# Graph attention: edge weights as pairs of f16 halves, three f16 products for one fp32

### What is the reference?

```python
h = jnp.maximum(_layernorm(x, axis=-1), 0.0)
# layer 0: attention
H = h @ W.T + b
s = H @ a_s
r = H @ a_r
e = jax.nn.leaky_relu(A * s + A * r.T, negative_slope=0.2)
att = jax.nn.softmax(jnp.where(A > 0, e, NEG), axis=1)
x = x + att @ H
h = jnp.maximum(_layernorm(x, axis=-1), 0.0)
# layer 1: diffusion and cosine attention
deg = jnp.clip(adj.sum(axis=1), 1.0)
dis = deg ** (-0.5)
diffusion = (dis[:, None] * adj * dis[None, :]) @ h - h
sim = h @ h.T / (norms[:, None] * norms[None, :])
attn = jax.nn.softmax(beta * sim * adj, axis=1)
x = x + diffusion + jax.nn.sigmoid(alpha) * (attn @ h - h)
```

### What was edited?

The fp32 edge weight becomes a 32-bit word of two f16 halves: the high half is the f16 part of the value, the low half the rest. The vectors `c` and `v`, of which the weight is the larger, are packed that way, so that the same VectorE instruction picks a whole word. TensorE makes three f16 products of each fp32 one (high x high, high x low, low x high), 24 products a tile where there were 8. H, scaled by a bound for each column, is split into a high half by ScalarE and a low half by VectorE. The edge counts move from VectorE to GpSimd, as 32-bit words of four bytes. The row vector `c` of the chunk at work lies in PSUM, and the sums of two chunks take three banks each. Setting up the bound for each column adds some small instructions at the start, and each chunk's sums are multiplied back by it.

```diff
-        gbuf = sb("gbuf", [P, T, A])
+        gbuf = sb("gbuf", [P, T, 2 * A], F16)
...
+        def halves(words):
+            return words.bitcast(F16).rearrange("p (i k) -> p k i", k=HALVES)
...
+            return BK * (c % 2)
...
+        cbp = area(3)
...
+            def count_edges(c, k):
+
+                m = c * TP + k
+                pool.wait_ge(p_ready, 2 * m + 2)
+                if k == 1:
+                    wait(pool, degb_ready, c)
+                    before = adj_words[:, 2 * m - 2:2 * m, :]
+                else:
+                    pool.wait_ge(count_step, c * (TP - 1) + k - 1)
+                    before = degw
+                nc.gpsimd.tensor_tensor(degw, before, adj_words[:, 2 * m:2 * m + 2, :], ALU.add).then_inc(count_step, 1)
+
+            for c in range(C):
+                for k in range(1, TP):
+                    count_edges(c, k)
+                    if c >= 1 and k == 3:
+                        power(POW_DIS(c - 1), dis, 1, chunk_cols[c - 1])
+                    if c >= 1 and k == 5:
+                        power(POW_LN1(c - 1), rstd, 0, chunk_cols[c - 1])
...
+            def high_G(part):
+                for t in range(*G_PARTS[part]):
+                    ins = nc.scalar.activation(gbuf[:, t, 0:D], H32[:, t, 0:D], ACT.Copy, scale=gj[:, t:t + 1])
+                ins.then_inc(g_high, 1)
...
+                    low, high = (halves(weights(n))[:, k, :] for k in range(HALVES))
+                    G = row(gbuf, 2 * k0 + t)
                     for r in range(R):
-                        mm = pe.matmul(acc(fb, r, A), weights(n)[:, r * P:(r + 1) * P], row(gbuf, 2 * k0 + t),
-                                       start=t == 0 and isinstance(k0, int) and r % BK == 0, stop=False,
+                        w = slice(r * P, (r + 1) * P)
+                        pe.matmul(acc(fb, r, A), high[:, w], G[:, 0:A],
+                                  start=t == 0 and isinstance(k0, int) and r % BK == 0, stop=False,
+                                  skip_group_check=True)
+                        pe.matmul(acc(fb, r, A), high[:, w], G[:, A:2 * A], start=False, stop=False,
+                                  skip_group_check=True)
+                        mm = pe.matmul(acc(fb, r, A), low[:, w], G[:, 0:A], start=False, stop=False,
...
 
-            def scale_H(part):
-                t0, t1 = G_PARTS[part]
-                nc.vector.tensor_tensor(gbuf[:, t0:t1, 0:D], gbuf[:, t0:t1, 0:D],
-                                        gj[:, t0:t1].unsqueeze(2).broadcast_to([P, t1 - t0, D]), ALU.mult)
-                nc.vector.tensor_copy(gbuf[:, t0:t1, D], gj[:, t0:t1]).then_inc(g_ready, 1)
-
-            def cap_c(q):
+            def weigh_ones():
+
+                nc.vector.tensor_copy(ones[:, :], bound)
+                pro.link(nc.vector.tensor_scalar(gbuf[:, :, D], gj[:, :], G_SCALE, None, ALU.mult))
+                nc.vector.scalar_tensor_tensor(out=gbuf[:, :, A + D], in0=gj[:, :], scalar=G_SCALE, in1=gbuf[:, :, D],
+                                               op0=ALU.mult, op1=ALU.subtract)
+
+            def low_G(part):
+                dve.wait_ge(g_high, part + 1)
+                for t in range(*G_PARTS[part]):
+                    ins = nc.vector.scalar_tensor_tensor(out=gbuf[:, t, A:A + D], in0=H32[:, t, 0:D],
+                                                         scalar=gj[:, t:t + 1], in1=gbuf[:, t, 0:D],
+                                                         op0=ALU.mult, op1=ALU.subtract)
+                ins.then_inc(g_ready, 1)
+
+            def pack(words, high, top):
+
+                pro.link(nc.vector.tensor_scalar(words, words, top, P_SCALE, ALU.min, ALU.mult))
+                pro.link(nc.vector.tensor_scalar(high.bitcast(U32), words.bitcast(U32), HIGH_BITS, None,
+                                                 ALU.bitwise_and))
+                pro.link(nc.vector.tensor_tensor(halves(words)[:, 0, :], words, high, ALU.subtract))
+                return nc.vector.tensor_copy(halves(words)[:, 1, :], high)
+
+            def pack_v():
+                dve.wait_ge(vg_ready, 1)
+                pro.link(pack(vj[:, :], disd[:, :], 1.0))
+                pro.link(nc.vector.tensor_scalar(vj[:, :], vj[:, :], 1.0 / EDGE, None, ALU.mult))
+
+            def pack_c(q):
                 dve.wait_ge(c_raw, q + 1)
-                w = slice(q * CW, (q + 1) * CW)
-                nc.vector.tensor_scalar(cb[:, w], cb[:, w], 1.0, None, ALU.min).then_inc(c_ready, 1)
+                pack(cb[:, q * CW:(q + 1) * CW], c_high, 1.0).then_inc(c_ready, 1)
+
+            def place_c(q):
+                dve.wait_ge(c_ready, q + 1)
+                wait(dve, p_ready, q * T)
+                pro.link(nc.vector.tensor_scalar(cbp, cb[:, q * CW:(q + 1) * CW], 1.0 / EDGE, None,
+                                                 ALU.mult))
...
-                nc.vector.scalar_tensor_tensor(out=weights(n), in0=cb[:, c * CW:(c + 1) * CW],
+                nc.vector.scalar_tensor_tensor(out=weights(n), in0=cbp,
                                                scalar=vj[:, bass.ds(t0 + t, 1)], in1=row(adj8, t0 + n),
                                                op0=ALU.max, op1=ALU.mult).then_inc(p_ready, 1)
...
-            def count_edges(c, k, k0=0):
-
-                m = k0 + c * TP + k
-                if isinstance(k0, int) and k == 0:
-                    return
-                if isinstance(k0, int) and k == 1:
-                    wait(dve, degb_ready, c)
-                    before = adj_pairs[:, 2 * m - 2:2 * m, :]
-                else:
-                    dve.wait_ge(count_step, m - 1)
-                    before = degs[:, :, :]
-                nc.vector.tensor_tensor(degs[:, :, :], before, adj_pairs[:, bass.ds(2 * m, 2), :],
-                                        ALU.add).then_inc(count_step, 1)
...
             def add_attention(c, rows):
 
+                fb = first_bank(c)
                 for r in rows:
-                    dst = res[:, c * R + r, :]
-                    ins = nc.vector.scalar_tensor_tensor(out=dst, in0=acc(first_bank(c), r, D), scalar=rden[:, r:r + 1],
-                                                         in1=dst, op0=ALU.mult, op1=ALU.add)
+                    ins = nc.vector.scalar_tensor_tensor(out=acc(fb, r, D), in0=acc(fb, r, D), scalar=rden[:, r:r + 1],
+                                                         in1=ones[:, :], op0=ALU.mult, op1=ALU.mult)
+                pro.link(ins)
                 if R - 1 in rows:
+                    for k, n in BANKS:
+                        w = slice(c * R + k * BK, c * R + k * BK + n)
+                        ins = nc.vector.tensor_tensor(res[:, w, :], accs(fb, k, n)[:, :, 0:D], res[:, w, :], ALU.add)
                     ins.then_inc(acc_free, 1)
...
-            cap_c(0)
-            dve.wait_ge(c_ready, 1)
+            pack_v()
+            pack_c(0)
+            place_c(0)
+            edge_weights(0, 0)
             dve.wait_ge(vg_ready, 2)
-            edge_weights(0, 0)
-            scale_H(0)
+            weigh_ones()
+            low_G(0)
             edge_weights(0, 1)
-            scale_H(1)
+            low_G(1)
             edge_pair(0, 1)
             edge_pair(0, 2)
             edge_pair(0, 3)
             for k in range(4, 13, 3):
-                scale_H(2 + (k - 4) // 3)
+                low_G(2 + (k - 4) // 3)
                 edge_pairs(0, k, k + 3)
+            pack_c(1)
             edge_pairs(0, 13)
-            cap_c(1)
             for c in range(1, C):
-                dve.wait_ge(c_ready, c + 1)
+                place_c(c)
```

More of the change, by code:

```diff
@@ L36 @@
 Y_SCALE = 16.0
+U32 = mybir.dt.uint32
+I32 = mybir.dt.int32
+HALVES = 2
+P_SCALE = 32768.0
+G_SCALE = 16384.0
+HIGH_BITS = 0xFFFFE000
+H_MAX = 11.4
+TINY = 1e-30
 def gat_then_cosine_diffusion(nc, x, adjT, WT, params, out):
@@ L82, in gat_then_cosine_diffusion @@
         ident = sb("ident", [P, P])
-        ones = sb("ones", [1, P])
+        ones = sb("ones", [P, P])
         ones16 = sb("ones16", [P, P], F16)
@@ L126, in gat_then_cosine_diffusion @@
         wk = flat(adj8[:, NT - T - 4:NT - T, :]).bitcast(F32)
+        wk2 = flat(adj8[:, NT - T - 8:NT - T - 4, :]).bitcast(F32)
+        abs_w, bound, tau, abs_b = (wk2[:, k * P:(k + 1) * P] for k in range(4))
+        H32 = flat(adj8[:, NT - T - 25:NT - T - 8, :]).bitcast(F32)[:, 0:T * A].rearrange("p (t a) -> p t a", a=A)
+        c_high = flat(adj8[:, NT - 8:NT - 4, :]).bitcast(F32)
         par_sb = wk[:, 0:4 * P + 4]
@@ L134, in gat_then_cosine_diffusion @@
         ws_sb = wk[:, 6 * P:7 * P]
-        adj_pairs = flat(adj8[:, :, :]).bitcast(U16).rearrange("p (n i) -> p n i", i=HW)
+        adj_words = flat(adj8[:, :, :]).bitcast(I32).rearrange("p (n i) -> p n i", i=CW // 4)
+        degw = flat(degs[:, :, :]).bitcast(I32).rearrange("p (k i) -> p k i", k=2)
         dh = flat(stage[:, :, :]).bitcast(F16).rearrange("p (t k d) -> p t k d", k=2, d=D)
@@ L140, in gat_then_cosine_diffusion @@
```

(92 more changed lines are left out.)

3 lines of the change are left out of this document (1 added, 2 removed).

### What did one profiled run look like?

One profiled execution on the slowest core, in us unless ns is written; L12 is line 12 of the kernel. 1 busy time (PEld: TensorE's weight loads), 2 busy tenths in 40 slices (PEclk: granted clock), 3 DMA queues, 4 the chain that ended last, 5 costly groups with the idle time before them and its releaser, 6 DMA issues.

```text
span 758.8 us, 19545 instructions
## 1 busy us (share of the span) xinstructions
PE 733.9 (97%) x7341; PEld 613.8 (81%) x7341; DVE 663.0 (87%) x987; ACT 557.3 (73%) x726; POOL 31.2 (4%) x25
## 2 busy tenths in 40 slices
PE   6899999999999988999999999999999999999996
PEld 6799999999999975888887777777777777777775
DVE  6698799899899897667677999999999999999997
ACT  4866653557557688777786888888888888888884
POOL 4000001002002003000000000000000000000000
PEclk9999999999999999999999999999999999999999
DMA  8688882888888600000000000000000000000000
GB/s 266 209 287 301 289 289 78 294 291 286 292 297 285 217 0 1 2 1 0 0 0 1 2 0 0 0 2 1 28 0 1 1 1 28 0 2 1 28 0 28
DMA packets 27097, 72.21 MB, mean 95 GB/s; under 512 B 2224, under 2 KB 10544, under 8 KB 27056
## 3 DMA queue, kind: packets, MB, share of 16 engines
q1 hardware_dynamic: 27056, 71.64, 28.4%
HBM read 69.54 MB, written 2.10 MB: 94 GB/s over the span
## 4 chain that ended last, share of the span: by engine, by line
PE 49%; DMA 20%; DVE 15%; ACT 9%; issue 5%; SPq 0%; DVEq 0%; POOL 0%; ACTq 0%
DMA stage<-adjT 20%; PE ps L710 17%; PE ps L673 11%; PE ps L725 6%; PE ps L723 6%; PE ps L726 6%; DVE stage L1138 5%; ACT adj L341 4%; DVE wt L1133 3%; PE ps L611 3%; ACT wt L434 1%; DVE wt L898 1%; DVE bst L784 1%; ACT adj L328 1%; DVE wt L1018 1%
## 5 line engine op out<-in xcount | busy, mean ns | idle before, releaser
L341 ACT ACTIVATE adj<-stage 128x1024 f32 (+1 forms) x128 | 134.1, 1055 | 78.5 <-DMA stage<-adjT 78.3
L710 PE MATMUL ps<-gbuf 128*128 128x512 f16 x768 | 186.5, 379 | 0.0
L723 PE MATMUL ps<-cbuf,stage 128*128 (+1 forms) x1024 | 182.3, 220 | 1.2 <-DVE stage L1138 1.2
L1133 DVE SCALAR_TENSOR_TENSOR wt<-ps,sc,adj 128x1024 f32<-128x1024 f32 x128 | 164.2, 1283 | 21.8 <-DVE stage L1138 13.0
L725 PE MATMUL ps<-cbuf,stage 128*128 (+1 forms) x1024 | 182.6, 222 | 0.0
L726 PE MATMUL ps<-cbuf,stage 128*128 (+1 forms) x1024 | 182.1, 219 | 0.0
L611 PE MATMUL ps<-gbuf,wt 128*128 (+1 forms) x1472 | 173.7, 276 | 2.0 <-DVE wt L898 1.8
L497 ACT ACTIVATE ps<-ps,sc 128x1024 f32<-128x1024 f32 x128 | 150.7, 1177 | 30.4 <-PE ps L710 30.1
L611 PEld LDWEIGHTS ps<-gbuf,wt 128*128 128x128 f32 x1472 | 168.7, 192 | 3.9 <-issue 2.8
L1138 DVE SCALAR_TENSOR_TENSOR stage<-wt,stage 128x1024 f16<-128x1024 f32 x128 | 155.6, 1216 | 2.2 <-ACT stage L503 2.2
L503 ACT ACTIVATE stage<-wt 128x1024 f16<-128x1024 f32 x128 | 135.3, 1057 | 27.8 <-PE ps L726 27.8
(11 more groups left out here) (106 smaller groups left out, 405.2 us busy)
## 6 DMA issues: line engine op xcount, KB each, us to landing
stage<-adjT SPq DMA_DIRECT2D x128, 512.0 KB, 5.8
res<-x SPq DMA_DIRECT2D x4, 512.0 KB, 6.9
out<-res SPq DMA_DIRECT2D x3, 512.0 KB, 3.2
out<-res SPq DMA_DIRECT2D x2, 256.0 KB, 2.3
adj<-params SPq DMA_DIRECT2D x1, 258.0 KB, 2.6
adj<-WT SPq DMA_DIRECT2D x1, 64.0 KB, 2.5
```

Source lines behind the costliest of these rows:

```text
L341: nc.scalar.activation(adj8[:, g * SLOTS + s, :], stage[:, s, :], ACT.Copy, scale=EDGE).then_inc(adj_kept, 1)
L710: mm = pe.matmul(ps[:, 2 * par + f, :], hnT[:, a, bass.ds(t * P, P)], hnT[:, b, bass.ds(c * CW + f * 512, 512)], start=(a, b) == (0, 0), s ...
L723: pe.matmul(acc(4, r, A), hi, hp[:, t, 0:A], start=first and r % BK == 0, stop=False, skip_group_check=True)
L1133: nc.vector.scalar_tensor_tensor(out=wt[:, par, :], in0=area(par), scalar=col(C_E0), in1=adj8[:, n, :], op0=ALU.subtract, op1=ALU.mult).th ...
```

### What were the times without the change?

| | us |
|---|---|
| median of three runs | 762.49 |
| span of the profiled execution | 758.8 |
| TensorE busy, whole span | 733.9 (97%) |
| VectorE busy | 663.0 (87%) |
| ScalarE busy | 557.3 (73%) |
| GpSimd busy | 31.2 (4%) |
| HBM read | 69.54 MB |

### Faster or slower?

Run time went up by 2.2%.

| | before | after |
|---|---|---|
| median, us | 763.09 (4 runs, 761.1 to 764.99) | 780.41 (4 runs, 779.82 to 781.42) |
| ratio to before | | 1.0225, 95% interval 1.0195 to 1.0255 |
| span of the profiled execution, us | 758.8 | 778.0 |
| TensorE, VectorE, ScalarE, GpSimd busy, us | 733.9, 663.0, 557.3, 31.2 | 699.4, 664.4, 566.4, 106.1 |

The kernel became 17 us slower, outside the range given. (Ratios and intervals are worked out from the fast executions one by one, so a ratio can differ a little from the quotient of the medians.)

The account below looks back on a forecast made before the run. Attention, ending near 278 us, was held to be bound by TensorE and DMA nearly together. With the limit passing to VectorE and DMA, three chunks of 55 us end it near 269 us, 9 us earlier: 753.5 us, range 738 to 768.

Parts of the forecast that it names:

- The first chunk pays: First chunk of attention: weights start about 5 us later, low halves make it VectorE-bound, so it ends near 103 us.
- ends near 103 us: Forecast end of the first attention chunk, with the hole in the loads staying.
- The later start: First attention chunk: its weights were to start about 5 us later than before.
- the low halves: Low halves of H, made by VectorE: an estimated 11 us of added work, making the first chunk VectorE-bound.
- TensorE falls to 1.38 us a tile: Attention stage: a tile becomes 24 f16 products, 1.38 us instead of 1.77, so TensorE no longer limits.
- The limit passes to VectorE at about 55 us a chunk: Attention: VectorE needs 41 us of weights and about 14 beside per chunk, as much as the DMA; 1.72 us a tile.
- VectorE is relieved by 10 to 15 us net: VectorE's work over the kernel: edge counts leave, smaller new work comes, net 10 to 15 us less.
- The terms that were named: VectorE: 60 counts leave, 41 us; low halves add 11, packing and placing the row vector 18, additions 5.
- The loads nearly limit, before and after, and a hole in them stays: Attention: DMA near-limiting at about 1.8 us a tile before, co-limiting at 1.72 after; the 120 to 140 us hole stays.
- The way to the other side that was named: GpSimd's counts slow VectorE's weight instruction by 0.13 us in 128 tiles, adding 16 us, near 770; slower overall had chance 0.28.

Follow-up runs that it names:

- the fastest version: Kernel after with high halves and c's exponentials earlier, 68 tiles stored ahead, next chunk's packing three pairs later, bound's small instructions and warming products moved: 756.69 us, ratio 0.9892.

### Why was the prediction wrong?

The prediction was 753.5 us (738 to 768); 780.4 were measured. **The main cause is an order of work, not a cost: in the first chunk VectorE waited 18.1 us, in two stops of 9.33 and 8.78 us, for the high halves of H (their f16 part), which ScalarE had in its list behind stores of edges that wait for loads.** With those halves written one group of stores earlier, and nothing else changed, the kernel took 766.0 in place of 780.4 us.

- *The step that failed: "The first chunk pays", by a later start and the low halves as VectorE's work, and "ends near 103 us".* VectorE ended its weights at about 120 us; of the 27 us between forecast and measurement some 17 lie here, and 7 in the three chunks behind it. The later start was foreseen (5 us, measured 7: 41.99 against 35.01 us), and so were the low halves (11 us, measured 32 x 378 ns = 12 us, 9.9 us busy). But each was read as VectorE's own work. That the input of the low halves comes from another engine, from a place in its list behind stores of later tiles, was put at nothing. Against the kernel before, the chunk lost 23.7 us: 18.1 by these waits, 7.0 by the later start, and the rest cancelled.
- *TensorE falls to 1.38 us a tile: right.* Where it sets the pace, in a version with the high halves earlier, 9 tiles took 12.52 us. One tile's 1.38 us are 0.78 of the 1.77 us before. The Trainium skill's page "FP8 and Floating Point Precision", section "TensorE Precision Notes", has a true fp32 product as four passes through the array; by that, three passes would be 0.75, an estimate. The trace, with 0.78, roughly agrees.
- *The limit passes to VectorE at about 55 us a chunk: nearly right in size, 56.4, 56.1 and 59.7 us, 7 us more than forecast in all three, but not by its work alone.* In the kernel with the high halves earlier and 68 tiles (not 52) stored ahead of ScalarE's stop, the second chunk has 14 tiles at VectorE's 2.1 us, while TensorE starves, and 18 at TensorE's 1.4 us; what TensorE loses in the first stretch it cannot make up in the second. So of the 12.5 us a chunk that TensorE's work falls by (32 tiles from 1.77 to 1.38 us) only 1.4 to 2.1 us arrived. That more weight buffers would even this out was not tried.
- *VectorE is relieved by 10 to 15 us net: wrong.* It is busy 664.4 us in place of 663.0. The terms that were named, 41 us less against 11, 18 and 5 more, leave 7 us already, and not 10 to 15. The 60 counts that left had cost 36 us and not 41 (0.60 us from the start of one to the start of the next instruction), and packing and placing the row vector took 21.5 us in place of 18 (the sum of their lengths); of these, the mask that cuts out the high half took 1.64 us each time beside GpSimd, 0.69 without.
- *The loads nearly limit, before and after, and a hole in them stays: mostly wrong.* The kernel before, allowed to store 68 tiles and not 52 ahead of ScalarE's stop for the statistics, has no hole and is 3.5 us faster; 8 to 13 were expected of a hole that limits. In the kernel after, the hole grew to 28 us without loads, but with more stored ahead, and the loads running through it, it took 779.7 us: VectorE was late, not the loads.
- *The way to the other side that was named, GpSimd slowing the weight instruction by a tenth, 770 us: it did not happen, and the time came out slower all the same, by another cause.* 1278 ns beside 1281, because the row vector lies in PSUM. With it put back into SBUF, in the kernel with the high halves earlier and more stored ahead, the instruction took 1470 ns and the kernel 783.0 in place of 763.4 us. The mechanism was real, and the change had already paid for its cure.
- *TensorE's clock is no cause.* Granted 0.87 and 0.76 in the mean from 60 to 100 us, so for part of the time at 1.2 GHz and not 2.4, after TensorE had stood idle for VectorE (20.9 us in four waits between 40 and 120 us). With products of ones put into those gaps it was granted 1.00, and the kernel took 782.7 us.

With ScalarE's high halves and exponentials earlier, and 68 tiles stored ahead, the three f16 products make 757 to 758 us, 0.9892 to 0.9926 of before. The kernel before with 68 tiles stored ahead alone makes 759.8 (0.9944). On one chip, side by side, the fastest version took 756.7 (755.2 to 758.3, six executions) and the kernel before with 68 tiles ahead 759.8 (758.2 to 761.1, ten): so some 3 us of its gain come with the change and its order of work, and the other 3.5 from storing further ahead, which the fp32 products allow as well. Whether ScalarE's exponentials earlier would help the fp32 products too was not run. What of VectorE's 56 us a chunk could be spread better was tried in one place only, the packing's, for 1 us at most, and stays open.

### What carries over to other kernels?

When a change splits one operand's preparation over two engines, look up where the new instruction lies in the other engine's list, and what the instructions in front of it wait for: an in-order engine passes on waits that have nothing to do with the operand. A hole in the loads says that something is late, not that loads are the limit; before counting on it, ask whether the consumer has tiles in stock. And a faster engine gained little here while its feeder worked in slow and fast stretches; whether larger buffers between the two would let it gain more, no run shows.

### What did the runs show of the hardware?

- VectorE's weight instruction with both of its large inputs, the row vector and the edges, in SBUF is slowed by GpSimd's adds beside it, from 1281 to 1444 ns in the kernel before, and from 1280 to 1470 ns in a version of the kernel after when its row vector went back from PSUM to SBUF. With one input in PSUM it was not slowed (1278 and 1280 ns). GpSimd's add took 1611 and 1785 ns beside the first kind, 1301 and 1336 ns beside the second. The Trainium skill's page "SBUF — State Buffer", section "Who interferes with whom", says that a VectorE instruction with two SBUF inputs contends with a GpSimd instruction that reads SBUF, and that one with at most one such input, outside the modes that use both of VectorE's ports, does not; the traces agree.
- The mask of 128 x 1024 32-bit words on VectorE took 694 ns at 37.9 us, with GpSimd idle, and 1644 ns in the other three places, with GpSimd counting; a 128 x 8 addition took 0.17 us at the start and the end, and 0.80 to 0.81 us in the three places between, where GpSimd was counting. That these wait for GpSimd's instruction to end was not tested by itself.
- The 32-bit integer add of 128 x 512 words on GpSimd takes 1.3 us, against 683 ns for the same bytes as 16-bit words on VectorE.
